# A graph layer with two column tiles per block instead of one, and segment sums kept in PSUM

## The diff under test

Each block from block 6 on now has two column tiles, so 14 tiles are gathered and 256 columns are copied: 112 by VectorE (in chunks of 16 and 12 per group) and 144 by ScalarE (20 and 16 per group). Each chunk's addresses are loaded ahead of the chunk; the first chunk of a group has been loaded before the group's add or relu, and on ScalarE the copies come ahead of the square root. The window sums are accumulated by TensorE in four PSUM banks (one per segment) at an address held in a register, in place of VectorE's adds into the ring in SBUF; ScalarE copies a finished segment to SBUF, and VectorE zeroes its bank. The one-hot matrix of a block is made in one instruction instead of four, the counts go to 32 partitions instead of 128, and the last two steps of an update are moved to the next block.

```diff
-COLUMN_TILE = TILES - 1
-DVE_COLUMNS = 64
-ACT_COLUMNS = P - DVE_COLUMNS
+BANK = 512
+COLUMN_TILES = 2
+FIRST_COLUMN_TILE = TILES - COLUMN_TILES
+COLUMNS = COLUMN_TILES * P
+DVE_CHUNKS = (16, 12)
+ACT_CHUNKS = (20, 16)
+DVE_COLUMNS = GROUPS * sum(DVE_CHUNKS)
+COUNTED = 32
...
+            def copy_segment(i, half, bank, before):
...
+                act.wait_ge(sums_ready, GROUPS * b)
+                if before:
+                    act.wait_ge(upd_step, STEPS * (b - 3) + 1)
+                act.activation(seg_sums[:, half, :, :].rearrange("p a n -> p (a n)"), banks[:, bank, 0:2 * SEG], ACT.Copy)\
+                   .then_inc(seg_copied, 1)
...
                 if ahead:
-                    act.wait_ge(columns_in[1 - half], 16 * (i + half - LISTED // 2 + 1))
+                    values = load_columns(slot, at, ACT_CHUNKS[0])
                 for s in range(GROUPS):
 
+                    if s == GROUPS - 1 and listed:
+                        act.wait_ge(columns_in[half], 16 * (i + 2 - LISTED // 2))
                     act.wait_ge(added[GROUPS * half + s], i + 1)
                     act.activation(msg[:, s, :], msg[:, s, :], ACT.Relu).then_inc(relu_done, 1)
+                    if ahead:
+                        for k, many in enumerate(ACT_CHUNKS):
+                            copy_columns(slot, at, values)
+                            at += many
+                            if k + 1 < len(ACT_CHUNKS) or s + 1 < GROUPS:
+                                values = load_columns(slot, at, ACT_CHUNKS[(k + 1) % len(ACT_CHUNKS)])
+                    if s == 1 and updates:
+                        copy_segment(i, half, bank, before)
                     if s >= 2 and updates:
                         square_root(b - LAG, s - 2)
-                    if ahead:
-                        columns(i, half, s)
...
                     if s == GROUPS - 1:
-                        tiles = min(tiles, GROUP - 1)
+                        tiles = min(tiles, GROUP - COLUMN_TILES)
...
+            def sum_group(group, s, half, place):
+
                 pe.wait_ge(relu_done, group + 1)
...
+                for j in range(GROUP):
+                    pe.matmul(seg_places[:, bass.ds(place, WINDOW)], msg[:, s, j * F:(j + 1) * F],
+                              onehot[:, half, GROUP * s + j, :], start=False, stop=(j == GROUP - 1), skip_group_check=True)
+                for j in range(GROUP):
+
+                    last = pe.matmul(seg_places[0:COUNTED, bass.ds(place + SEG, WINDOW)], ones[:, 0:COUNTED],
+                                     onehot[:, half, GROUP * s + j, :].bitcast(BF16)[:, 1::2],
+                                     start=False, stop=(j == GROUP - 1), skip_group_check=True)
+                last.then_inc(sums_ready, 1)
...
+                block_places = load_places(GROUPS * b - 1, GROUPS)
...
-                    accumulate(group - 1, (s - 1) % GROUPS, bases[s])
...
+                at = 0
+                make_onehot(i, half)
+                if ahead:
+                    values = load_columns(slot_next, at, DVE_CHUNKS[0])
                 for s in range(GROUPS):
...
                     if ahead:
-                        columns(i, half, s)
+                        for k, many in enumerate(DVE_CHUNKS):
+                            copy_columns(slot_next, at, values)
+                            at += many
+                            if k + 1 < len(DVE_CHUNKS) or s + 1 < GROUPS:
+                                values = load_columns(slot_next, at, DVE_CHUNKS[(k + 1) % len(DVE_CHUNKS)])
+                    if s == 0 and updates and before:
+                        if stores:
+
+                            fourth(out_stored[1 - half], 16 * (i + half - 2))
```

More of the change, by code:

```diff
@@ L84, in graph_layer @@
     SEG = NT + WINDOW
+    assert DVE_COLUMNS + GROUPS * sum(ACT_CHUNKS) == COLUMNS and 2 * SEG <= BANK and 2 * F + 1 <= 2 * SEG
     assert (NB - 2 - LISTED) % QUAD == 0 and LISTED % 2 == 0
@@ L161, in carve @@
             return acc[:, 1, spare[0] - columns:spare[0]]
[L163 to L168, removed]
+        turned_x = carve(2 * COLUMNS).rearrange("p (a n) -> p a n", a=2)
+        column_f = carve(COLUMN_TILES * NB).rearrange("p (a n) -> p a n", a=COLUMN_TILES)
+        column_i = carve(COLUMNS).bitcast(I32)
+        column_at = carve(2 * COLUMNS).bitcast(I32).rearrange("p (a n) -> p a n", a=2)
         places = carve(1 + GROUPS * NB).bitcast(I32)
+        onehot = carve(2 * TILES * WINDOW).rearrange("p (a j n) -> p a j n", a=2, j=TILES)
+        seg_sums = carve(2 * 2 * SEG).rearrange("p (h a n) -> p h a n", h=2, a=2)
+        seg_last = carve(REST * 2 * SEG).rearrange("p (t a n) -> p t a n", t=REST, a=2)
         y_out = acc[:, 1, COLS - STAGED:COLS].rearrange("p (k n) -> p k n", k=YRING)
@@ L211, in graph_layer @@
         prep = sem("prep")
-        acc_zeroed = sem("acc_zeroed")
+        seg_zeroed = sem("seg_zeroed")
+        seg_copied = sem("seg_copied")
+        last_copied = sem("last_copied")
         places_in = sem("places_in")
@@ L285, in block_of, with products_of, seg_bank @@
             return 2 * i + half
[L287 to L296, removed]
+        def products_of(bank):
+            return [(banks[0:NT, bank, 0:F], banks[0:NT, bank, F:2 * F], banks[0:NT, bank, 2 * F:2 * F + 1])]
+        def seg_bank(t):
+            return 4 + t % SEGMENTS
         def register_values(eng, ap, least, most):
@@ L425, in square_root, with load_columns, copy_columns @@
                    .then_inc(sqrt_done, 1)
[L427 to L433, removed]
+            def load_columns(slot, at, many):
+                return register_values(mybir.EngineType.Activation, column_at[0:1, slot, at:at + many],
+                                       COLUMN_BASE, COLUMN_BASE + 4 * (n_nodes - 1))
+            def copy_columns(slot, at, values):
                 for e, value in enumerate(values):
-                    to = turned_at[slot] + at + e + COLS
+                    to = COLS + slot * COLUMNS + at + e
                     ins = act.activation(x_bytes[:, 4 * to:4 * to + 4], x_bytes[:, bass.ds(value - COLUMN_BASE, 4)],
@@ L438, in columns, with relu @@
                 ins.then_inc(act_columns, 1)
-            def relu(i, half, updates=True, ahead=False):
+            def copy_segment(i, half, bank, before):
                 b = block_of(i, half)
+                act.wait_ge(sums_ready, GROUPS * b)
[3 more added lines that the diff above has]
+                   .then_inc(seg_copied, 1)
+            def relu(i, half, updates=True, ahead=False, listed=False, bank=None, before=True):
+                b = block_of(i, half)
+                slot = 1 - half
+                at = DVE_COLUMNS
                 if ahead:
-                    act.wait_ge(columns_in[1 - half], 16 * (i + half - LISTED // 2 + 1))
+                    values = load_columns(slot, at, ACT_CHUNKS[0])
                 for s in range(GROUPS):
+                    if s == GROUPS - 1 and listed:
+                        act.wait_ge(columns_in[half], 16 * (i + 2 - LISTED // 2))
                     act.wait_ge(added[GROUPS * half + s], i + 1)
                     act.activation(msg[:, s, :], msg[:, s, :], ACT.Relu).then_inc(relu_done, 1)
+                    if ahead:
[6 more added lines that the diff above has]
+                        copy_segment(i, half, bank, before)
                     if s >= 2 and updates:
                         square_root(b - LAG, s - 2)
-                    if ahead:
-                        columns(i, half, s)
             act.wait_ge(const_made, CONSTS)
-            zero(ring[:, :, :].rearrange("p a n -> p (a n)"))
             act.wait_ge(prep, PREP - 3)
@@ L481, in _ @@
             relu(0, 1, updates=False)
-            relu(1, 0)
-            relu(1, 1)
-            relu(2, 0)
+            relu(1, 0, bank=seg_bank(0), before=False)
+            relu(1, 1, bank=seg_bank(1))
+            relu(2, 0, listed=True, bank=seg_bank(2))
             act.nop().then_inc(act_columns, 1)
-            relu(2, 1, ahead=True)
+            relu(2, 1, ahead=True, listed=True, bank=seg_bank(3))
             with act.Fori(0, QUADS) as k:
                 for q in range(QUAD):
-                    relu(LISTED // 2 + 2 * k + q // 2, q % 2, ahead=True)
-            relu(NB // 2 - 1, 0)
-            relu(NB // 2 - 1, 1)
+                    relu(LISTED // 2 + 2 * k + q // 2, q % 2, ahead=True, listed=True, bank=seg_bank(LISTED + q - LAG))
+            relu(NB // 2 - 1, 0, bank=seg_bank(NB - 2 - LAG))
+            relu(NB // 2 - 1, 1, bank=seg_bank(NB - 1 - LAG))
+            act.wait_ge(sums_ready, NS)
+            act.activation(seg_last[:, 0:2, :, :].rearrange("p t a n -> p t (a n)"),
+                           banks[:, seg_bank(NB - LAG):seg_bank(NB - LAG) + 2, 0:2 * SEG], ACT.Copy).then_inc(last_copied, 1)
             square_root(UPDATES - 1, 0, REST)
@@ L618, in edge_products @@
```

(148 more changed lines are left out.)

127 lines of the change are left out of this document (50 added, 77 removed).

## The program it belongs to

```python
# x (12500, 128), edge_attr (212500, 128), dst sorted in rising order
msg_in = concatenate([x[src], edge_attr], -1)
msg = relu(msg_in @ W_msg + b_msg)                 # W_msg (256, 128)
summed = segment_sum(msg, dst, n)
counts = segment_sum(ones, dst, n)
mean_msg = summed / maximum(counts, 1)[:, None]
h = concatenate([x, mean_msg], -1) @ W_upd + b_upd
h = layernorm(h) * gamma + beta
out = layernorm(x + relu(h + x))
```

## Baseline

| | before |
|---|---|
| median of 3 runs | 2001.32 us (2001.31 to 2002.0) |
| the profiled execution's own time | 2006.81 us |
| its span in the profile | 2005.0 us |
| TensorE busy | 1594.3 us (80%), mean granted clock 0.612 |
| VectorE busy | 1396.6 us (70%) |
| ScalarE busy | 946.0 us (47%) |
| GpSimd busy | 1501.9 us (75%) |
| chain that ended last | GpSimd 72%, issue 23%, TensorE 2% |

### One profiled run, no edit

The page is one execution under the profiler, slowest core; times in us unless marked ns, Lnnn a source line. Parts: engine busy times, 40 slices in busy tenths (PEclk is TensorE's granted clock), DMA queues, the critical chain, the costliest instruction groups (busy, mean ns, idle before and its releaser), DMA issues.

```text
span 2005.0 us, 45381 instructions
## 1 busy us (share of the span) xinstructions
PE 1594.3 (80%) x9490; PEld 1549.3 (77%) x9490; DVE 1396.6 (70%) x9280; ACT 946.0 (47%) x6845; POOL 1501.9 (75%) x1575
## 2 busy tenths in 40 slices
PE   6989767777879777878878779878777887788776
PEld 5879767777878777878878779777777877788776
DVE  4467777767767667767767767667667667767674
ACT  1235555445455454454445444545545544545541
POOL 7777777777777777777777777777777777777773
PEclk8965677766555666555556655556666556556565
DMA  9744344434434334344344344343343343343341
GB/s 295 237 140 124 107 127 126 124 106 127 125 106 127 120 109 126 108 123 126 105 126 124 105 128 122 106 127 123 106 128 122 107 127 109 122 127 115 114 123 42
DMA packets 127598, 250.11 MB, mean 125 GB/s; under 512 B 46056, under 2 KB 85282, under 8 KB 113890
## 3 DMA queue, kind: packets, MB, share of 16 engines
q1 hardware_dynamic: 75337, 141.59, 21.3%
q0 software_dynamic: 50048, 102.60, 19.0%
q10 hardware_dynamic: 1921, 3.43, 0.6%
HBM read 234.43 MB, written 13.06 MB: 123 GB/s over the span
## 4 chain that ended last, share of the span: by engine, by line
POOL 72%; issue 23%; PE 2%; DVE 1%; DMA 1%; ACT 0%; POOLq 0%; SPq 0%; DVEq 0%
POOL rows L520 72%; PE banks L598 1%; DMA acc<-xT 1%; DVE acc L772 0%; DMA y_rows<-acc 0%; PE banks L624 0%; PE banks L622 0%; DMA rows<-y_rows,src_idx 0%; PE banks L609 0%; DVE most L788 0%; DVE least L786 0%; PE banks L653 0%; PE banks L630 0%; ACT rows L419 0%; DVE stats L909 0%
## 5 line engine op out<-in xcount | busy, mean ns | idle before, releaser
L520 POOL DMA_INDIRECT rows<-y_rows,src_idx x1468 | 1406.6, 958 | 447.7 <-issue 447.7
L630 PEld LDWEIGHTS banks<-onehot,msg 128*128 128x128 f32 x3328 | 667.4, 297 | 416.4 <-issue 273.7
L630 PE MATMUL banks<-onehot,msg 128*128 128x48 f32 x3328 | 684.0, 372 | 374.4 <-ACT msg L447 367.6
L622 PE MATMUL banks<-wm,edge_buf 128*128 128x128 f32 x3328 | 756.0, 397 | 0.0
L436 ACT ACTIVATE acc<-acc 128x4 uint8 x6208 | 633.4, 190 | 218.6 <-issue 215.6
L622 PEld LDWEIGHTS banks<-wm,edge_buf 128*128 128x128 f32 x3328 | 659.9, 293 | 0.0
L1000 DVE COPY acc<-acc 128x4 uint8 x6208 | 505.3, 197 | 183.6 <-issue 183.4
L447 ACT ACTIVATE msg<-msg 128x512 f32<-128x512 f32 x416 | 258.9, 622 | 278.0 <-DVE msg L1035 243.4
L1035 DVE TENSOR_TENSOR msg<-banks,rows 128x512 f32<-128x512 f32 x404 | 277.3, 686 | 149.8 <-DMA rows<-y_rows,src_idx 126.6
L424 ACT ACTIVATE stdev<-moments,eps 120x1 f32<-120x1 f32 (+1 forms) x206 | 60.7, 294 | 511.3 <-DVE moments L914 508.1
L859 DVE TENSOR_TENSOR onehot<-iota_f,dst_rel 128x192 f32<-128x192 f32 x416 | 146.4, 352 | 109.9 <-issue 106.1
(11 more groups left out here) (90 smaller groups left out, 721.4 us busy)
## 6 DMA issues: line engine op xcount, KB each, us to landing
edge_buf<-edgesT SPq DMA_DIRECT2D x104, 1024.0 KB
rows<-y_rows,src_idx POOLq DMA_INDIRECT x1468
acc<-xT SPq DMA_DIRECT2D x25, 256.0 KB, 6.5
y_rows<-acc SPq DMA_DIRECT2D x25, 256.0 KB, 5.2
xT_buf<-xT SPq DMA_DIRECT2D x102, 60.0 KB
x_buf<-x_rows SPq DMA_DIRECT2D x102, 60.0 KB
out<-out_buf SPq DMA_DIRECT2D x102, 60.0 KB
acc<-columns_of_blocks SPq DMA_DIRECT2D x97, 0.5 KB
```

Of the source, the lines that this page charges most:

```text
L520: pool.indirect_dma_start(into[:, j * F:(j + 1) * F], None, table, bass.IndirectOffsetOnAxis(ap=indices[:, tile:tile + 1].bitcast(U32), ax ...
L622: last = pe.matmul(z, edges[:, tile * P:(tile + 1) * P], wm[:, 1, :], start=True, stop=x_cols is None)
L630: pe.matmul(bank_sum, msg[:, s, j * F:(j + 1) * F], hot[:, j, :], start=(first and j == 0), stop=(final and j == GROUP - 1), skip_group_ch ...
```

## Timing with the edit

Change in run time: +18.5%.

| | before | after |
|---|---|---|
| median | 2001.66 us (4 runs, 2001.31 to 2005.11) | 2369.64 us (4 runs, 2366.96 to 2382.21) |
| the profiled execution's own time, its span | 2006.81 us, 2005.0 us | 2371.13 us, 2369.2 us |
| TensorE busy | 1594.3 us | 1719.3 us |
| VectorE busy | 1396.6 us | 1678.6 us |
| ScalarE busy | 946.0 us | 1723.4 us |

The ratio is 1.1846, 95% interval 1.1802 to 1.1891: 368 us slower. The direction was forecast, the size was not: 2,165 us was predicted and the range ended at 2,290. The granted clock of TensorE is the same in both profiles, so it does not make the difference.

The account below looks back on a forecast made before the run. The prediction took ScalarE and VectorE to become the bound instead of GpSimd, at about 20.7 us per block: 97 x 1.7 = 165 us more, so 2,165 us, range 1,900 to 2,290.

Parts of the forecast that it names:

- GpSimd sets the pace before; without one gather per block it would need 17.7 us per block: GpSimd's gathers in steady blocks: 15 make 18.9 us of a 19 us block; 14 x 1.26 = 17.7 us, kernel about 1,880 us.
- The bound moves from GpSimd to ScalarE and VectorE: Steady blocks: 128 more single-column copies per block on ScalarE and VectorE make these two the bound, about 20.7 us per block.
- ScalarE needs 18.2 us per block for the work and 2.4 us for register loads that follow copies: ScalarE's block: copies 14.7, relus 2.5, square roots and segment copy about 1.0 us; four loads at 0.6 us; about 20.6 us.
- VectorE goes towards 20 us: 15.9 us busy and eight load gaps of 0.47 us: VectorE's block: 13.0 us busy, less four ring adds of 0.25 us, plus 48 copies of 0.081 us; load gaps added.
- TensorE was said to have slack only at the upper level of its clock: TensorE gains two products and one load of places, with slack only at the upper clock level; no time given.
- So a block takes 20.7 us: Whole block, bound by ScalarE and VectorE: 1.7 us more in each of 97 blocks, 165 us more, 2,165 us.
- The strongest way to the other side: all loads hidden, 1,925 us: Sequencers hide all loads behind queued copies: ScalarE needs 18.2 us per block, kernel about 1,925 us; faster given 0.33.

## Review

### Why the prediction had the direction and not the size

The main cause of the 368 us: the second column tile, together with the new segment copy, makes ScalarE and VectorE wait for each other. ScalarE's copy of a finished segment out of PSUM was queued behind 36 single-column copies (3.58 us), and VectorE, whose program has the step that needs it ahead of the next group's add, stood about 2.8 us per block for it (286.7 us in all); on that add ScalarE's next relu then waited. With that one copy moved ahead of the 36, and nothing else changed, the kernel took 2150.3 us instead of 2369.6: 219 us. The other 149 us over the 2001 us of before are VectorE's own work, copies and stands, at 20.35 us per block: with the segment copy ahead and 48 of VectorE's 112 copies per block replaced by four wider ones (which bring other data), the kernel took 2001.4 us; with 64 of ScalarE's 144 replaced in the same way instead, it stayed at 2150.6 us.

Point by point:

- *GpSimd sets the pace before; without one gather per block it would need 17.7 us per block.* Right as far as shown: 97 gathers went, and GpSimd's busy time fell from 1501.9 to 1400.8 us. With two column tiles it was not the bound in any kernel, so nothing of that saving was seen at the end. With one column tile in the changed kernel, GpSimd set the end as before (2010.2 us, one run).
- *The bound moves from GpSimd to ScalarE and VectorE.* Right; the chain of waits went from 72% GpSimd to 37% VectorE and 30% ScalarE. It moved to the two in turn, not to the longer of them.
- *ScalarE needs 18.2 us per block for the work and 2.4 us for register loads that follow copies.* The work was right to 5% (18.2 us, against 17.4 us busy in one block of 21.8). The loads were wrong: 0.6 us each, for the four that follow copies, was too much. After, 36 copies with a load in their midst take 3.58 us without a gap, and the idle time before all 13,968 copies is 0.9 us, where it was 218.6 us before for 6,208. The values for the first chunk are loaded ahead of the relu, and the second load (1.15 us on ScalarE's sequencer, the median of 776) runs while copies do. What can be seen stands behind a group's last copy, 0.34 us before the segment copy (32.9 us in 96 times). When ScalarE did become the bound (segment copy ahead, fewer copies on VectorE), its block took 18.7 us, not 20.6. The Trainium skill's page "Advanced Engine Details and Errata", section "Sequencer and Instruction Queues", says that the sequencer pushes engine instructions into a queue, where they wait for their semaphores and resources, while it starts control instructions itself. If a register load counts as such, it would be hidden behind queued copies by that rule, and on ScalarE the trace agrees, with those 0.9 us.
- *VectorE goes towards 20 us: 15.9 us busy and eight load gaps of 0.47 us.* Right in sum: with the segment copy out of its way a block took 20.35 us, VectorE busy for about 16.4 us of it. The gaps are not eight of 0.47 us: one of 0.58 us stands before the add of one segment's overflow onto the next, similar ones before other steps of the update, and about 3 us once per turn of the loop, four blocks. TensorE was said to have slack only at the upper level of its clock; in a block at a granted clock of 0.50, the lower level (1.2 GHz), it was busy 18.3 of 21.8 us, so it had some there too.
- *So a block takes 20.7 us.* This is the step that failed. It took the larger of two engines' sums, as if each ran on its own, and left out that the change puts a new two-way dependence between them. A block took 22.63 us, 2.3 us more than the 20.35 us that VectorE needs without the wait for the segment copy. In the block read in the trace the chain spends 12.6 us on VectorE and then 9.2 us on ScalarE (two relus, 72 copies, the segment copy), 21.8 us in all; the turn of the loop adds 3.2 us to every fourth block. The diff showed the order on ScalarE (copies, then the segment copy, then the square root), and the changed kernel the wait in VectorE's first update step; neither entered the sum. That 2,165 us is near the 2150.3 us measured with the segment copy ahead is in part luck: the sum went by ScalarE's loads, which cost little, and VectorE's work set that time.
- *The strongest way to the other side: all loads hidden, 1,925 us.* The condition nearly came true on ScalarE, and the time did not, since ScalarE was not the bound; where it was, with the segment copy ahead and fewer copies on VectorE, the kernel took 2001.4 us.

The range (1,900 to 2,290) missed because waiting between the engines was in neither of its ends; the one uncertainty that was worked out is how much of the loads is hidden.

The turn of the loop, not in the prediction either, costs 3.2 us of VectorE's time every four blocks. The kernel before has such stands too (3.3 to 4.0 us, once in four blocks), and there GpSimd's gathers set the pace over them. With eight blocks in a turn the changed kernel took 2348.1 us, 22 us less.

### What to carry to other kernels

When work moves off the engine that sets the pace onto two engines that feed each other, add up the loop of dependences through both (here 12.6 us on VectorE and 9.2 us on ScalarE), and not only each engine's own time. An instruction that another engine waits for belongs ahead of a long row of small ones in its engine's program: here one 0.45 us copy behind 3.6 us of copies cost 219 us. A wait that is taken away uncovers what it hid: 56 us in which VectorE waited for nothing that the profile shows, where its next register load stands, came to light behind it.

### What the runs showed of the hardware

- A load of registers between two runs of copies on ScalarE cost nothing that can be seen: 36 copies at 0.099 us (3.58 / 36), 0.9 us idle before them over the whole kernel, while the load itself took 1.15 us on the sequencer. Where the load has another instruction behind it instead of copies, some of it shows: 0.34 us per block before ScalarE's segment copy, and, with that copy moved ahead, 0.58 us before VectorE's overflow add (56.2 us in 97 times). That all of this is the load, and not in part the waits that the sequencer also carries out there, is not shown.
- At the turn of a loop VectorE stood 3.2 us (72.6 us in 23 waits; with half as many turns 37.0 us in 20, of which 11 are of about 3 us and 9 of 0.4 us). The Trainium skill's page "Runtime: NRT & Kernel Launch", section "Instruction fetch mechanics", says that a taken branch to code that is not held at the time must wait for a fetch. The waits fit with that; no run here shows that the fetch is what the engine waited for.
- Single-column copies are priced by the piece, not by the byte: 4 bytes per partition took 0.083 us on VectorE (906.1 / 10864) and 0.099 us on ScalarE, so twelve of them on VectorE about 1.0 us, and one copy of 48 bytes 0.20 us (77.5 us for 388).
